# Inputs of the first four tiles loaded at once, and a new order of the first ten turns

## What was changed

Tiles 0 and 1 take the first LayerNorm's input from `x1[0]` and `x1[1]`, which were loaded anyway for the residual; the inputs of tiles 2 and 3 are loaded into `sq` and `un`. All four loads are issued without waiting for transposes. `act_xh` of these tiles writes into `xb` and now waits itself until `xb` has been transposed. The semaphores of the up weights' loads go from three groups to two. The five written-out lists hold nearly the same work in another order; of the new ones, the beginnings of SyncE's and TensorE's and VectorE's up to tile 1's `x_lo` are shown, and ScalarE's and GpSimd's are left out.

```diff
-        WL = (6, 3)
+        WL = (6, 2)
...
+        def xin(t):
+
+            return xb[:, :] if t.first >= 4 else x1[t.first][:, :] if t.first < 2 else (sq, un)[t.first - 2][:, :, :].rearrange("p h d -> p (h d)")
+
...
+        s_x_st = sem("s_x_st")
...
         def sp_x_in(e, t):
-            if t.has(1):
-                e.wait_ge(S_["x_T"], t.done(1))
+
+            if t.first < 4:
+                e.dma_start(xin(t), x_rows[tokens(t), :]).then_inc(s_x_st, 16)
+                return
+            e.wait_ge(S_["x_T"], t.done(1))
             e.dma_start(xb[:, :], x_rows[tokens(t), :]).then_inc(S_["x_in"], 16)
 
...
+            sp_w_in(e, 0, 0); sp_w_in(e, 0, 1); sp_w_in(e, 0, 2); sp_w_in(e, 0, 3); sp_x1_in(e, T[0]); sp_w_in(e, 0, 4); sp_w_in(e, 0, 5); sp_w_in(e, 0, 6)
+            sp_w_in(e, 0, 7); sp_x1_in(e, T[1]); sp_w_in(e, 0, 8); sp_w_in(e, 0, 9); sp_w_in(e, 0, 10); sp_c_in(e, T[0]); sp_x_in(e, T[2]); sp_x_in(e, T[3])
+            sp_w_in(e, 1, 0); sp_w_in(e, 1, 1); sp_w_in(e, 1, 2); sp_g_in(e); sp_w_in(e, 1, 3); sp_w_in(e, 1, 4); sp_w_in(e, 1, 5); sp_w_in(e, 1, 6)
+            sp_w_in(e, 1, 7); sp_w_in(e, 1, 8); sp_w_in(e, 1, 9); sp_w_in(e, 1, 10); sp_c_in(e, T[1]); sp_c_in(e, T[2]); sp_c_in(e, T[3]); sp_w_in(e, 2, 0)
+            sp_c_in(e, T[4]); sp_cn_in(e, T[0]); sp_x_in(e, T[4]); sp_w_in(e, 2, 1); sp_w_in(e, 2, 2); sp_w_in(e, 2, 3); sp_rows_out(e, T[3]); sp_w_in(e, 2, 4)
...
+            pe_w_row(e, 0); pe_x_T(e, T[0]); pe_w_all(e, 0); pe_c_T(e, T[0]); pe_x_T(e, T[1]); pe_w_tr(e, 0, 0); pe_g_T(e); pe_w_tr(e, 0, 1); pe_c_T(e, T[1])
+            pe_x_T(e, T[2]); pe_c_T(e, T[2]); pe_gate_mm(e, T[1]); pe_w_tr(e, 0, 2); pe_c_T(e, T[3]); pe_w_tr(e, 0, 3); pe_x_T(e, T[3]); pe_gate_mm(e, T[3])
+            pe_pick_mm(e, T[3]); pe_w_tr(e, 0, 4); pe_w_tr(e, 0, 5); pe_w_tr(e, 0, 6); pe_c_T(e, T[4]); pe_w_row(e, 1); pe_w_tr(e, 0, 7); pe_w_tr(e, 0, 8)
+            pe_row_T(e, T[3]); pe_w_all(e, 1); pe_w_tr(e, 0, 9); pe_w_tr(e, 0, 10); pe_x_T(e, T[4]); pe_w_tr(e, 1, 0); pe_qk(e, T[0]); pe_w_tr(e, 1, 1)
+            pe_c_T(e, T[5]); pe_w_tr(e, 1, 2); pe_w_tr(e, 1, 3); pe_x_T(e, T[5]); pe_st_mm(e, T[0]); pe_w_tr(e, 1, 4); pe_gate_mm(e, T[5]); pe_w_tr(e, 1, 5)
+            pe_u(e, T[0]); pe_w_tr(e, 1, 6); pe_w_tr(e, 1, 7); pe_w_row(e, 2); pe_w_tr(e, 1, 8); pe_w_tr(e, 1, 9); pe_qk(e, T[1]); pe_w_all(e, 2)
+            pe_w_tr(e, 1, 10); pe_c_T(e, T[6]); pe_x_T(e, T[6]); pe_st_mm(e, T[1]); pe_u(e, T[1]); pe_qk(e, T[2]); pe_c_T(e, T[7]); pe_gu(e, T[0], 0)
+            pe_x_T(e, T[7]); pe_gu(e, T[0], 1); pe_gate_mm(e, T[7]); pe_gu(e, T[0], 2); pe_pick_mm(e, T[7]); pe_u(e, T[2]); pe_st_mm(e, T[2]); pe_qk(e, T[3])
...
         def act_ln1_sum(e, t):
-            e.wait_ge(S_["x_in"], t.dma(1))
+            if t.has(4):
+                e.wait_ge(S_["x_in"], t.dma(1, 4))
+            else:
+                e.wait_ge(s_x1_in[t.first] if t.first < 2 else s_x_st, 16 if t.first < 2 else 32)
             if t.has(1):
                 e.wait_ge(S_["ln1"], t.of(4, -2))
-            e.activation(junk[:, :], xb[:, :], ACT.Identity, accum_out=ss1[:, 0:1]).then_inc(S_["ln1"], 1)
+            e.activation(junk[:, :], xin(t), ACT.Identity, accum_out=ss1[:, 0:1]).then_inc(S_["ln1"], 1)
...
-            e.activation(junk[:, :], xb[:, :], ACT.Square, bias=nm1[:, :], accum_out=ss1[:, 1:2]).then_inc(S_["ln1"], 1)
+            e.activation(junk[:, :], xin(t), ACT.Square, bias=nm1[:, :], accum_out=ss1[:, 1:2]).then_inc(S_["ln1"], 1)
...
         def act_xh(e, t):
             e.wait_ge(S_["ln1_nb"], t.done())
             e.wait_ge(S_["ln1"], t.of(4, 2))
-            e.activation(xb[:, :], xb[:, :], ACT.Identity, bias=nb1[:, :], scale=rs1[:, :]).then_inc(S_["xh"], 1)
+            if t.has(1):
+                e.wait_ge(S_["x_T"], t.done(1))
+            e.activation(xb[:, :], xin(t), ACT.Identity, bias=nb1[:, :], scale=rs1[:, :]).then_inc(S_["xh"], 1)
...
+            dve_w_am(e, 0, 7); dve_w_t(e, 0, 0); dve_w_q(e, 0, 0); dve_w_am(e, 0, 8); dve_w_am(e, 0, 9); dve_w_am(e, 0, 10); dve_w_t(e, 0, 1); dve_w_wm(e, 0)
+            dve_w_q(e, 0, 1); dve_w_top(e, 0); dve_w_wi(e, 0, 1); dve_w_t(e, 0, 2); dve_w_pw(e, 0); dve_w_ws(e, 0); dve_g_sum(e); dve_w_q(e, 0, 2)
+            dve_w_t(e, 0, 3); dve_w_am(e, 1, 0); dve_w_q(e, 0, 3); dve_w_am(e, 1, 1); dve_w_t(e, 0, 4); dve_w_am(e, 1, 2); dve_w_q(e, 0, 4); dve_w_am(e, 1, 3)
+            dve_w_t(e, 0, 5); dve_w_am(e, 1, 4); dve_w_t(e, 0, 6); dve_w_q(e, 0, 5); dve_w_wi(e, 1, 0); dve_w_q(e, 0, 6); dve_w_am(e, 1, 5); dve_w_t(e, 0, 7)
+            dve_w_lo(e, 0, 0); dve_w_q(e, 0, 7); dve_w_t(e, 0, 8); dve_w_lo(e, 0, 1); dve_w_am(e, 1, 6); dve_w_q(e, 0, 8); dve_w_t(e, 0, 9); dve_w_am(e, 1, 7)
+            dve_w_q(e, 0, 9); dve_w_lo(e, 0, 2); dve_w_am(e, 1, 8); dve_w_am(e, 1, 9); dve_w_t(e, 0, 10); dve_w_lo(e, 0, 3); dve_w_am(e, 1, 10); dve_w_t(e, 1, 0)
+            dve_w_q(e, 0, 10); dve_w_lo(e, 0, 4); dve_w_wm(e, 1); dve_w_lo(e, 0, 5); dve_F(e, T[3]); dve_a(e, T[3]); dve_w_wi(e, 1, 1); dve_M(e, T[3])
+            dve_w_q(e, 1, 0); dve_w_top(e, 1); dve_w_lo(e, 0, 6); dve_row3(e, T[3]); dve_row4(e, T[3]); dve_w_t(e, 1, 1); dve_w_q(e, 1, 1); dve_w_pw(e, 1)
+            dve_w_lo(e, 0, 7); dve_w_am(e, 2, 0); dve_w_ws(e, 1); dve_w_t(e, 1, 2); dve_w_t(e, 1, 3); dve_w_lo(e, 0, 8); dve_w_q(e, 1, 2); dve_w_am(e, 2, 1)
+            dve_w_am(e, 2, 2); dve_w_q(e, 1, 3); dve_w_lo(e, 0, 9); dve_w_t(e, 1, 4); dve_w_q(e, 1, 4); dve_w_t(e, 1, 5); dve_w_lo(e, 0, 10); dve_w_am(e, 2, 3)
+            dve_C(e, T[0], 1); dve_w_q(e, 1, 5); dve_w_am(e, 2, 4); dve_w_lo(e, 1, 0); dve_w_wi(e, 2, 0); dve_Sd(e, T[0]); dve_C(e, T[0], 0); dve_w_lo(e, 1, 1)
+            dve_w_t(e, 1, 6); dve_w_q(e, 1, 6); dve_w_t(e, 1, 7); dve_w_am(e, 2, 5); dve_w_q(e, 1, 7); dve_w_t(e, 1, 8); dve_St(e, T[0]); dve_w_lo(e, 1, 2)
+            dve_w_lo(e, 1, 3); dve_w_t(e, 1, 9); dve_mc(e, T[3]); dve_w_q(e, 1, 8); dve_w_lo(e, 1, 4); dve_w_q(e, 1, 9); dve_w_am(e, 2, 6); dve_w_lo(e, 1, 5)
+            dve_w_am(e, 2, 7); dve_w_am(e, 2, 8); dve_w_am(e, 2, 9); dve_nr_neg(e, T[0]); dve_w_am(e, 2, 10); dve_w_lo(e, 1, 6); dve_w_wm(e, 2); dve_nr(e, T[0])
+            dve_w_wi(e, 2, 1); dve_w_lo(e, 1, 7); dve_nq(e, T[0]); dve_vr(e, T[0]); dve_w_t(e, 1, 10); dve_w_q(e, 1, 10); dve_n2(e, T[0]); dve_w_lo(e, 1, 8)
+            dve_w_top(e, 2); dve_ve(e, T[0]); dve_w_lo(e, 1, 9); dve_w_pw(e, 2); dve_C(e, T[1], 1); dve_w_lo(e, 1, 10); dve_C(e, T[1], 0); dve_w_ws(e, 2)
+            dve_hn(e, T[0]); dve_x1(e, T[0]); dve_Sd(e, T[1]); dve_w_t(e, 2, 0); dve_w_t(e, 2, 1); dve_w_q(e, 2, 0); dve_w_q(e, 2, 1); dve_xam(e, T[0])
+            dve_w_t(e, 2, 2); dve_nr_neg(e, T[1]); dve_sd2(e, T[0]); dve_w_t(e, 2, 3); dve_xt(e, T[0]); dve_w_q(e, 2, 2); dve_xi(e, T[0]); dve_nr(e, T[1])
+            dve_St(e, T[1]); dve_xn(e, T[0]); dve_w_lo(e, 2, 0); dve_w_t(e, 2, 4); dve_x_t(e, T[0]); dve_nq(e, T[1]); dve_w_t(e, 2, 5); dve_x_q(e, T[0])
+            dve_n2(e, T[1]); dve_xs(e, T[0]); dve_w_q(e, 2, 3); dve_vr(e, T[1]); dve_x_lo(e, T[0]); dve_ve(e, T[1]); dve_w_q(e, 2, 4); dve_C(e, T[2], 1)
+            dve_hn(e, T[1]); dve_w_q(e, 2, 5); dve_x1(e, T[1]); dve_w_t(e, 2, 6); dve_w_lo(e, 2, 1); dve_w_lo(e, 2, 2); dve_w_q(e, 2, 6); dve_w_t(e, 2, 7)
+            dve_w_lo(e, 2, 3); dve_C(e, T[2], 0); dve_xam(e, T[1]); dve_w_t(e, 2, 8); dve_w_lo(e, 2, 4); dve_sd2(e, T[1]); dve_w_lo(e, 2, 5); dve_xs(e, T[1])
+            dve_xt(e, T[1]); dve_w_lo(e, 2, 6); dve_w_q(e, 2, 7); dve_w_t(e, 2, 9); dve_w_q(e, 2, 8); dve_h(e, T[0], 0); dve_xi(e, T[1]); dve_w_q(e, 2, 9)
+            dve_Sd(e, T[2]); dve_w_t(e, 2, 10); dve_w_q(e, 2, 10); dve_ham(e, T[0], 0); dve_xn(e, T[1]); dve_w_lo(e, 2, 7); dve_w_lo(e, 2, 8); dve_h(e, T[0], 1)
+            dve_x_t(e, T[1]); dve_h(e, T[0], 2); dve_ham(e, T[0], 1); dve_ham(e, T[0], 2); dve_w_lo(e, 2, 9); dve_ht(e, T[0]); dve_x_q(e, T[1])
+            dve_w_lo(e, 2, 10); dve_hinv(e, T[0]); dve_x_lo(e, T[1]); dve_hs(e, T[0]); dve_F(e, T[7]); dve_hm(e, T[0]); dve_St(e, T[2]); dve_h_t(e, T[0], 1)
...
```

More of the change, by code:

```diff
@@ L274, in mlstm_fp4_ffn @@
                  lambda b: w_down[:, b * P:(b + 1) * P].rearrange("(j p) n -> p j n", p=P)]
-        T = [Tile(n) for n in range(12)]
+        T = [Tile(n) for n in range(NT)]
         FIRST = 10
@@ L421, in sp_start @@
         def sp_start(e):
[L422 to L429, removed]
@@ new lines, in sp_start @@
+            sp_mb_in(e, T[0]); sp_w_in(e, 2, 5); sp_x_in(e, T[5]); sp_w_in(e, 2, 6); sp_c_in(e, T[5]); sp_w_in(e, 2, 7); sp_w_in(e, 2, 8); sp_w_in(e, 2, 9)
+            sp_wb_in(e, T[0]); sp_c_in(e, T[6]); sp_x_in(e, T[6]); sp_w_in(e, 2, 10); sp_mb_in(e, T[1]); sp_cn_in(e, T[1]); sp_wb_in(e, T[1]); sp_x_in(e, T[7])
+            sp_mb_in(e, T[2]); sp_xqT(e, T[0]); sp_c_in(e, T[7]); sp_wb_in(e, T[2]); sp_w_T(e, 0); sp_w_T(e, 1); sp_w_T(e, 2); sp_w_T(e, 3); sp_mb_in(e, T[3])
+            sp_cn_in(e, T[2]); sp_x_in(e, T[8]); sp_w_T(e, 4); sp_w_T(e, 5); sp_w_T(e, 6); sp_wb_in(e, T[3]); sp_c_in(e, T[8]); sp_w_T(e, 7); sp_x1_in(e, T[2])
@@ L434, in _ @@
```

(53 more changed lines are left out.)

83 lines of the change are left out of this document (26 added, 57 removed).

## The program it belongs to

```python
x = x + xattn(layernorm(x), ctx)          # x: 8 x 1024 x 512, ctx the same
x = x + ffn(layernorm(x))

def xattn(q, k=ctx, v=ctx):               # 8 heads of 64
    ig, fg = [q, k, v] @ igate_w.T + b, [q, k, v] @ fgate_w.T + b
    log_D = tril(cumsum(log_sigmoid(fg))_s - cumsum(log_sigmoid(fg))_t + ig_t)
    m = max_t(log_D);  C = (q k^T / 8) * exp(log_D - m)
    h = C v / (max(|sum_t C|, exp(-m)) + 1e-6)
    return layernorm_per_head(h) * norm_w

def ffn(x):                               # 512 -> 1408 -> 512
    h = silu(fp4(x) @ fp4(w_gate).T) * (fp4(x) @ fp4(w_up).T)
    return fp4(h) @ fp4(w_down).T         # fp4: blocks of 16, scale max|x|/6, nearest of 15 values
```

## The kernel as it stood

| what | value |
|---|---|
| median of three runs | 1918.18 us (1911.75 to 1920.0) |
| the profiled execution's own time | 1919.79 us |
| its span in the profile | 1918.1 us |
| TensorE busy | 1803.8 us, 94% |
| VectorE busy | 1553.7 us, 81% |
| ScalarE busy | 1422.0 us, 74% |
| GpSimd busy | 1184.2 us, 62% |
| granted TensorE clock, mean | 0.976 of full speed |

### Its profile

How to read it: one execution, slowest core, us unless ns; L and a number is a source line. 1 busy time by engine, 2 the same in 40 slices (tenths; PEclk the granted TensorE clock), 3 DMA queues, 4 the chain that set the end, 5 groups by cost and what they waited for, 6 DMA issues and landing times. The chain is left out here.

```text
span 1918.1 us, 37202 instructions
## 1 busy us (share of the span) xinstructions
PE 1803.8 (94%) x11577; PEld 1049.3 (55%) x11577; DVE 1553.7 (81%) x3213; ACT 1422.0 (74%) x2958; POOL 1184.2 (62%) x1189
## 2 busy tenths in 40 slices
...
GB/s 218 103 77 105 103 117 120 106 114 114 106 114 112 125 98 114 118 125 100 112 113 113 116 111 116 104 109 119 124 103 110 118 117 106 115 103 95 96 68 62
DMA packets 342405, 211.99 MB, mean 111 GB/s; under 512 B 275233, under 2 KB 281889, under 8 KB 342209
## 3 DMA queue, kind: packets, MB, share of 16 engines
...
## 5 line engine op out<-in xcount | busy, mean ns | idle before, releaser
L472 PE MATMUL bank<-wgTh,xqT 128*128 128x512 f16 (+1 forms) x1536 | 558.0, 363 | 16.7 <-DMA xqT<-xqs 15.2
L472 PE MATMUL bank<-wuTh,xqT 128*128 128x512 f16 (+1 forms) x1536 | 557.4, 363 | 0.0
L1054 POOL TENSOR_TENSOR stage<-stage,hs 128x512 f32<-128x512 f32 (+1 forms) x192 | 191.1, 995 | 442.2 <-DVE stage L1262 442.2
L596 PE MATMUL bank<-wdTh,work 128*128 128x512 f16 x704 | 268.9, 382 | 12.5 <-DMA work<-stage 12.5
L472 PE MATMUL bank<-wgTl,xqT 128*128 128x512 f16 (+1 forms) x768 | 278.9, 363 | 0.0
L472 PE MATMUL bank<-wuTl,xqT 128*128 128x512 f16 (+1 forms) x768 | 278.8, 363 | 0.0
L597 PE MATMUL bank<-wdTl,work 128*128 128x512 f16 x704 | 267.6, 380 | 0.0
L598 PE MATMUL bank<-wdTh,work 128*128 128x512 f16 x704 | 267.5, 380 | 0.0
L1107 POOL TENSOR_TENSOR stage<-stage,hinv 128x512 f32<-128x512 f32 (+1 forms) x192 | 240.2, 1253 | 15.9 <-DVE hinv L1347 15.9
L472 PEld LDWEIGHTS bank<-wgTh,xqT 128*128 128x128 f16 x1536 | 157.4, 102 | 165.7 <-DMA xqT<-xqs 30.1
L472 PEld LDWEIGHTS bank<-wuTh,xqT 128*128 128x128 f16 x1536 | 164.0, 107 | 129.5 <-issue 2.4
...
## 6 DMA issues: line engine op xcount, KB each, us to landing
...
wb<-warp_dram SPq DMA_DIRECT2D x128, 128.0 KB, 3.0
...
```

The lines of the kernel that those rows point to most:

```text
L472: i = e.matmul(o[:, 0:width], x, w[:, c, n0:n0 + width], start=first and k < 2, stop=last and k >= 4)
L596: e.matmul(DOWN[:, :], hi, wdT[0][:, c0 + c, :], start=(c0 + c == 0), stop=False)
L1054: e.tensor_tensor(blocks(hx[:, n0:n0 + w]), blocks(hx[:, n0:n0 + w]), per_block(hs2[:, n0 // BLOCK:(n0 + w) // BLOCK]), ALU.mult).then_inc ...
```

## Timing with the edit

Change in run time: -0.2%.

The changed kernel takes 1912.97 us (median of 12 runs, 1909.07 to 1918.29) against 1917.82 us for the kernel before in the same comparison (12 runs): 4.85 us less, a ratio of 0.998 with a 95% interval of 0.9972 to 0.9989. It is faster, by 0.25%, where 12 us, some 0.6%, were forecast.

What follows compares the result with a forecast made beforehand. TensorE bounds the long middle, VectorE's weight quantisation paces the first ten turns; two thirds of VectorE's 17.6 us idle time, 12 us, come off 1918 us, giving 1906 us, range 1889 to 1922 us.

Steps and rivals of the forecast that it cites:

- The gates come earlier: Scan of tile 3's forget gates, at 61.95 us before: fourteen fewer 128x512 weight operations ahead on VectorE, some 9 us.
- Tile 0's FFN input comes about 7 us earlier, its first product at about 129 us: Last quantised half of tile 0's FFN input: eleven fewer operations ahead on VectorE; TensorE's FFN start moves from 139.68 us.
- Not all of it is kept: Tile 1's same half, at 158.81 us before, comes earlier only by the VectorE idle time that goes away.
- Two thirds of 17.6 us of VectorE's idle time go, 12 us: First ten turns: of VectorE's 17.6 us waiting for other engines, two thirds go, 12 us off the kernel's time.
- the three stretches: Three 20 us stretches in the first ten turns, with VectorE idle 5.2, 4.0 and 8.4 us.
- The strongest way to the other side: Gate weights load behind 19 large transfers; VectorE and TensorE could stall: 8 us lost, 1926 us; slower had chance 0.12.

## Looking back

### Why the prediction was right in its direction and wrong in its size

The time, 1912.97 us, lies inside the range of 1889 to 1922 us, but the 12 us that were forecast came out as 4.85, and the change of 0.25% falls within 0.5%, which the prediction gave 0.34, against 0.54 for faster by over 0.5%.

The main cause of the outcome: the new order gives tile 0 a lead of 12 to 13 us, but the same weight work still has to pass through VectorE and its partners before the next tiles, and only about 3 us of the lead are left when the repeated turns begin. Tile 2's scores start 2.7 us earlier (111.67 against 114.39 us), its gate products in turn 10 3.2 us earlier (193.57 against 196.81), and the kernel takes 4.85 us less (1912.97 against 1917.82, ratio 0.998). VectorE's lists show where the lead went: ahead of tile 3's gate scan stand 51 weight operations of 128x512 instead of 65, but ahead of tile 1's state update, the last thing that TensorE waits for before tile 2's scores in both kernels (4.80 us after, 3.96 before), there are 106 instead of 107. The work was put off behind tile 0, not taken away. With about 10 us of VectorE's rounding of the up weights left out on top, the ratio falls further to 0.9957, some 4.4 us: the weight work was still in the way.

**The gates come earlier.** Right, and undersized. The forecast counted some 9 us by fourteen fewer weight operations ahead of tile 3's gate scan; the scan started 17.0 us earlier.

**Tile 0's FFN input comes about 7 us earlier, its first product at about 129 us.** Right, and undersized again: 15.4 us and 126.35. Of the eleven operations fewer that were counted ahead of it, seven are on weights; the other four belong to attention and its residual sum.

**Not all of it is kept, because tile 1's input has no less VectorE work ahead of it.** Right. That input was ready 4.2 us earlier (154.60 against 158.81 us), and tile 1's first product came 3.4 us earlier, at 163.01.

**Two thirds of 17.6 us of VectorE's idle time go, 12 us.** This is the step that failed. In the three stretches that were counted, 5.3 us of the idle time went, and 2.4 us came back in the stretch between them that was not counted (140 to 160 us, 3.0 to 5.4 us idle). Over the first 200 us, idle time fell by 5.6 us, from 40.4 to 34.8. The share that would go was an assumption; no row stood behind it. Nor did idle time turn into gain one for one. VectorE's first 400 operations are the same set in both kernels; its waits among them fell by 6.2 us, from 50.3 to 44.1, but the operations themselves kept it busy for 210.3 instead of 207.4 us, and the 400th ended 3.2 us earlier (254.43 against 257.67). Over the whole execution VectorE is busy 3.0 us longer (1556.7 against 1553.7). The early loads with the old order kept it busy for 207.1 us in these 400, four variants of the new order for 210.4 to 212.7, so the longer operations go with the new order. New waits took the place of the old ones: 3.0 us for ScalarE's rounding step of the first product, 2.6 for its silu, 2.4 for its half of tile 1's input.

**The strongest way to the other side: VectorE stalls on the gate weights' sum, and TensorE where tile 0's products now stand ahead of tile 7's gates.** VectorE did not stall; the sum ran at 20.86 us without a wait. TensorE did stall just ahead of tile 0's products, for 11.69 us on tile 7's context, but that was not on the path: with the context loaded earlier the ratio was 0.9984. Another wait, 8.96 us for VectorE's masked scores, stood right behind.

**What part of the change pays.** The early loads with the old order gave a ratio of 1.0008 (0.9999 to 1.0017), so the gain needs the new order. The new order without the early loads was not tried. What makes up the 82 us from tile 2's scores to tile 2's gate products in turn 10 stays open: they came out between 81.7 and 83.2 us in the kernel before, the changed one and four variants. In that stretch moving one wait away showed the next one: with tile 1's transposing DMA issued earlier, its products came 2 us earlier after the scores, waited 2.63 us further on, and the ratio was 0.9985. TensorE's clock was not tested as a rival: between 40 and 60 us its granted clock (1 is 2.4 GHz, 0.5 the lower level of 1.2 GHz) was 1.00 in the mean before and 0.69 after, over the first 200 us 0.80 and 0.78.

The Trainium skill, in "Trainium Architecture — The Big Picture", section "Inside one NeuronCore", says that each engine has its own instruction stream and meets the others only through semaphores. The traces agree: when tile 0's products were put later on TensorE, and its first silu later on ScalarE, VectorE, whose list was left as it was, waited 22.1 us for the first of them, and the kernel took 1936.13 us.
